# Ternary feed-forward: the multiplication by the token scale moves from GpSimd to VectorE

### What does this kernel compute?

```python
def act_quant(x):
    scale = 127.0 / jnp.clip(jnp.max(jnp.abs(x), axis=-1, keepdims=True), 1e-05)
    return jnp.clip(jnp.round(x * scale), -128, 127) / scale

def bit_linear(x, w):
    xq = x + jax.lax.stop_gradient(act_quant(x) - x)
    wq = w + jax.lax.stop_gradient(weight_quant(w) - w)
    return jnp.einsum('bsd,hd->bsh', xq, wq)

h = bit_linear(x, w1)                                   # 256 -> 1024
h = depthwise_conv1d(h.transpose(0, 2, 1), conv_w, conv_b)   # three taps along the sequence
h = jax.nn.silu(h.transpose(0, 2, 1))
return bit_linear(h, w2)                                # 1024 -> 256
```

### Which lines change?

GpSimd's block is taken out. VectorE does the same 32 multiplications, in place, inside `quantise_hidden`: chunk m+1 is multiplied right before chunk m is rounded, and chunk 0 just before chunk 1. Semaphores and their counts stay, now raised by VectorE.

```diff
-            @block.gpsimd
-            def _(pool):
-                for b in range(BATCH):
-                    pool.wait_ge(r2b_ready, b + 1)
-                    for m8 in range(HC):
-                        pool.tensor_tensor(hs[:, b % 2, m8], hs[:, b % 2, m8], r2b[:], ALU.mult).then_inc(scaled, 1)
-
             @block.vector
...
+                def scale_hidden(b, m8):
+                    v.wait_ge(r2b_ready, b + 1)
+                    v.tensor_tensor(hs[:, b % 2, m8], hs[:, b % 2, m8], r2b[:], ALU.mult).then_inc(scaled, 1)
+
                 def quantise_hidden(b, m8):
+                    if m8 == 0:
+                        scale_hidden(b, 0)
+                    if m8 + 1 < HC:
+                        scale_hidden(b, m8 + 1)
                     v.wait_ge(scaled, b * HC + m8 + 1)
                     v.tensor_scalar(q2[:, m8], hs[:, b % 2, m8], MAGIC, MAGIC, ALU.add, ALU.subtract).then_inc(q2_ready, 1)
```

### What did one profiled run look like?

How to read it: one execution, slowest core, us unless ns; L and a number is a source line. 1 busy time by engine, 2 the same in 40 slices (tenths; PEclk the granted TensorE clock), 3 DMA queues, 4 the chain that set the end, 5 groups by cost and what they waited for, 6 DMA issues and landing times. The chain is left out here.

```text
span 3086.4 us, 47125 instructions
## 1 busy us (share of the span) xinstructions
PE 2348.4 (76%) x14418; PEld 1775.1 (58%) x14418; DVE 2090.1 (68%) x3555; ACT 1084.0 (35%) x2096; POOL 617.6 (20%) x581
## 2 busy tenths in 40 slices
PE   5899444535799948861648999999846499999997
PEld 3688323431577737761535555555446388888886
DVE  5799699966699966657967777777256554545453
ACT  2455253501344422210525666665601322222221
POOL 4322022222322222202342333333100000000000
PEclk9999776767999979985978999999876599999999
DMA  3000000001000010000440111111093400000001
GB/s 114 1 0 0 28 0 0 1 23 34 11 15 15 16 62 14 17 4 20 137 124 24 50 43 43 42 43 29 18 189 99 150 15 15 15 15 17 13 14 55
DMA packets 138822, 117.60 MB, mean 38 GB/s; under 512 B 7444, under 2 KB 124052, under 8 KB 138388
## 3 DMA queue, kind: packets, MB, share of 16 engines
q1 hardware_dynamic: 138500, 115.29, 12.9%
q10 hardware_dynamic: 144, 0.00, 0.0%
HBM read 72.94 MB, written 42.21 MB: 37 GB/s over the span
## 5 line engine op out<-in xcount | busy, mean ns | idle before, releaser
L1766 DVE TENSOR_REDUCE attention_negmax<-attention_psum_a 128x2 f32<-128x1024 f32 (+3 forms) x384 | 348.3, 953 | 134.6 <-PE attention_psum_a L1679 78.8
L1802 ACT ACTIVATE attention_weights<-attention_psum_b 128x512 f32<-128x512 f32 (+3 forms) x768 | 321.4, 504 | 196.7 <-PE attention_psum_b L1705 194.7
L1705 PE MATMUL attention_psum_b<-attention_qT,attention_kT 64*128 64x512 f32 (+3 forms) x768 | 241.1, 420 | 24.3 <-ACT attention_qT L1792 12.2
L2252 ACT ACTIVATE moe_hf<-moe_psum_hidden 128x512 f32<-128x512 f32 x176 | 104.5, 599 | 316.2 <-PE moe_psum_hidden L114 305.3
L513 POOL TENSOR_TENSOR cross_l_probs<-cross_l_probs,cross_l_mx 128x1024 f32<-128x1024 f32 x64 | 129.8, 2029 | 388.1 <-DVE cross_l_mx L554 388.1
L1673 PE MATMUL attention_psum_a<-attention_kT,attention_qT 64*128 64x512 f32 (+3 forms) x768 | 183.7, 419 | 29.7 <-DVE attention_qT L1759 18.5
L1705 PEld LDWEIGHTS attention_psum_b<-attention_qT,attention_kT 64*128 64x128 f32 x768 | 119.4, 190 | 103.4 <-ACT attention_weights L1802 59.9
L1623 POOL TENSOR_SCALAR_AFFINE_SELECT attention_weights<-attention_weights 128x512 f32<-128x512 f32 x128 | 81.2, 635 | 421.0 <-ACT attention_weights L1802 419.6
L112 PE MATMUL cross_l_psum_out<-l_Bh,cross_l_ph 128*128 (+1 forms) x512 | 147.7, 288 | 5.2 <-DVE cross_l_pl L549 5.2
L1721 PE MATMUL attention_psum_pv<-attention_weights,attention_v_in 128*32 128x512 f32 (+3 forms) x1536 | 149.7, 508 | 1.5 <-POOL attention_weights L1623 1.5
L114 PE MATMUL cross_l_psum_out<-l_Bh,cross_l_pl 128*128 (+1 forms) x512 | 145.0, 283 | 0.0
(11 more groups left out here) (378 smaller groups left out, 6939.1 us busy)
## 6 DMA issues: line engine op xcount, KB each, us to landing
qkv<-qkv_out SPq DMA_DIRECT2D x32, 512.0 KB, 2.9
attention_qk_in<-qkv SPq DMA_DIRECT2D x16, 512.0 KB, 4.2
attention_v_in<-qkv SPq DMA_DIRECT2D x16, 512.0 KB, 4.2
attended<-attention_attended SPq DMA_DIRECT2D x32, 256.0 KB, 2.5
residual_attended<-attended SPq DMA_DIRECT2D x32, 256.0 KB, 10.0
residual_inverse<-inverse_sums SPq DMA_DIRECT2D x32, 256.0 KB, 8.6
xf_turned<-router_xs SPq DMA_DIRECT2D x32, 256.0 KB, 2.0
moe_xs<-xf_turned SPq DMA_DIRECT2D x8, 1024.0 KB, 6.3
```

Source lines behind the costliest of these rows:

```text
L1705: pe.matmul(bank[:, 0:cols.stop - cols.start], kT[q, k, h // 2, j * P:(j + 1) * P], qT[q, k, h // 2, cols], start=True, stop=True).then_in ...
L1766: v.tensor_reduce(nm[:, f, i, 2 * p:2 * p + 2], ring_a[x % 2][:, :, 0:n_cols], AX.X, ALU.max, negate=True)\
L1802: act.activation(pt[:, x % PT, h, lo:HALF], ring_b[(k + y) % 3][:, 0:HALF - lo], ACT.Exp).then_inc(b_read.sem, 1)
L2252: act.activation(hf[:, j % 2], hid[u % RING][:], ACT.Gelu).then_inc(act_read.sem, 1)
```

### What were the times without the change?

| what | before |
|---|---|
| median of 3 runs | 3081.87 us (3080.17 to 3091.61) |
| the profiled execution, its span | 3088.34 us, 3086.4 us |
| busy over the span: PE, DVE, ACT, POOL | 76%, 68%, 35%, 20% |
| from 430 to 490 us (round 1), busy DVE, PE, ACT, POOL | 58.66, 21.64, 23.80, 18.61 us |
| from 505 to 565 us (round 2), busy DVE, PE, ACT, POOL | 59.44, 20.32, 24.39, 18.61 us |
| the multiplications on GpSimd (line 832) | 32, mean 2545 ns |
| their starts in round 1, 2 and 4 | 438.2, 514.26 and 642.58 us |
| the running maximum on VectorE (line 891), most instances | 1.22 us |
| its two instances at 592.54 and 600.94 us | 3.21 and 3.20 us |

### What happened to the run time?

Faster: a run takes 0.75% less time than it did.

| what | before | after |
|---|---|---|
| median of 5 runs | 3082.37 us (3080.17 to 3091.61) | 3061.19 us (3055.93 to 3065.66) |
| ratio, 95% interval | 1 | 0.9925 (0.9905 to 0.9945) |
| span of the profiled execution | 3086.4 us | 3059.4 us |
| input quantisation of round 1, from its maximum to the next convolution | 23.53 us | 7.45 us |
| same stretch, round 0 | 7.45 us | 7.45 us |

The kernel became faster by 21 us of median; the ratio says 23 us, between 17 and 29. Up to the start of `rstd` the two traces differ by 24.09 us (677.17 - 653.08), of which 0.66 us were there before the change could act: the maximum in round 0 starts at 393.56 us before and at 392.90 us after. So the stage gave 23.4 us.

A forecast was written before the change was run, and what follows sets the result against it. VectorE was taken to bound the kernel where the change acts. Added multiplications, quantisation, round 3 and round 4 summed to 27.1 - 32.2 - 10.4 - 8.4 = -23.9 us, giving 3058 us, between 3049 and 3070.

The forecast's parts named there:

- That VectorE bounds the stage: Rounds 1 and 2: VectorE busy 58.66 and 59.44 of 60 us, so its gains or losses are the kernel's.
- The added work: Rounds 1 to 3: eight multiplications each on VectorE, 1.13 us apiece like the running maximum, add 27.1 us.
- The quantisation of the inputs: Rounds 1 and 2: contention with GpSimd ends, 23.53 us falls to 7.45, giving back 16.1 us each, 32.2 us.
- Round 3: Three roundings and two maxima no longer stretched by GpSimd give back 3 x 2.15 + 2 x 2.0 = 10.4 us.
- Round 4: Eight multiplications and roundings on VectorE, started at 642.5, end near 656.4 in place of 664.84, 8.4 us earlier.
- The sum: Whole kernel: 27.1 - 32.2 - 10.4 - 8.4 = -23.9 us.
- a smaller risk: Later stages, bound by TensorE at a changing clock, shift by some microseconds.
- The other side: Stretching not from GpSimd stays; only 27.1 us added and round 4's 8.4 count: about 3101 us; chance of slower 0.03.

### Why was the prediction right?

**The main cause.** The kernel became faster because GpSimd no longer multiplies while VectorE, which bounds this stage, works. In the kernel before, VectorE's roundings and scalings in SBUF and its operations with two inputs in SBUF stood while a GpSimd multiplication ran: an 8-element operation began 0.36 us after the start of a multiplication (2.36 us in the median), ended with it at about 440.60 us, and took 2.00 us in place of 0.17. With 32 idle multiplications put back on GpSimd on a tile nobody reads, the kernel took 3113.29 us against 3061.19; with no multiplications on either engine it took 3020.11, where the kernel before, measured beside these runs, took 3084.19. So taking the multiplications off GpSimd was worth 60 us (0.9805 of the time before), VectorE pays about 36.5 of them back for doing the 32 itself, and what is left is the gain. Of the 23.9 us that the rounds became shorter, 15.3 lie in rounds 1 to 3 and are these waits less the added work. The other 8.5 lie in round 4, where the roundings had followed GpSimd's multiplications one by one: there one multiplication took GpSimd 2.78 us (median) and takes VectorE 1.13 from start to start. How much of these 8.5 us is the faster engine and how much the end of the waits, no run separates.

**That VectorE bounds the stage** held. With the multiplications left out the stage ended 36.5 us earlier than in the kernel after, the full 32 x 1.13 us. The reason given, that VectorE was busy for 58.66 and 59.44 of 60 us, was weaker than it looked: an operation that waits inside itself counts as busy, and 16.1 us of the busy time of each of these rounds were such waits.

**The added work**, foreseen as 1.13 us for each multiplication and 27.1 us in rounds 1 to 3, was taken from the running maximum of the same shape. The multiplications took 1.13 us from start to start.

**The quantisation of the inputs**, from its maximum to the next convolution, foreseen to fall from 23.53 to 7.45 us in rounds 1 and 2, fell to 7.45 us in both. With the eight added multiplications the rounds became 6.99 and 6.98 us shorter, where 16.1 - 9.0 = 7.1 was foreseen.

**Round 3**, foreseen as 9.0 us of multiplications added and 10.4 us given back by three roundings and two maxima that no longer wait, changed by -1.37 us. **Round 4**, foreseen as 8.4 us shorter because VectorE multiplies faster than GpSimd, became 8.54 us shorter.

**The sum** was foreseen as -23.9 us; the four rounds give -23.9 and the stage -23.4. The median fell by 21.2 us, to 3061.19 where 3058 was foreseen and 3049 to 3070 was the range; by the ratio it is 23 us, between 17 and 29. A difference of 3 us lies within that interval. The two profiled executions differ by 27.0 us, 2.9 more than at the end of this stage; that remainder lies in later stages, which run the same instructions. Some microseconds there had been named as a smaller risk, from TensorE's changing clock. The mean granted clock of that stretch reads 0.90 in both executions, which is too coarse to tell (2.9 us are 0.12% of it), and the cause of the remainder stays open.

**The other side**, that the stretching has another cause than GpSimd and only the added work counts (3101 us), is ruled out twice: idle GpSimd work brings the stretching back, and when GpSimd did its old work some 6 us later, the quantisation took 7.45 us and the maxima and roundings behind it were stretched in its place.

**What the prediction did not say** is what sets the length of a wait and why some operations wait and others do not; it took the waits that it counted from the trace. The Trainium skill has a rule, in "SBUF — State Buffer", section "Who interferes with whom": VectorE and GpSimd share a pair of SBUF ports, which the one that comes first keeps for its whole instruction, and VectorE needs it with two inputs in SBUF, while GpSimd reads SBUF, or in a mode that uses both ports. The runs agree with it; that the scalings and roundings, with one input, ran in such a mode is not to be seen in a trace. An 8-element operation of 0.17 us took 2.00 us beside multiplications of 2.36 us, and 0.76 us beside pieces of 1.04 us. The maximum of two SBUF tiles took 3.20 us in place of 1.22. The convolutions, with one of their inputs in PSUM, took 1.28 us beside GpSimd's work as without it.

Also not said: in rounds 1 and 2 the change of engine isn't needed for the gain. With all multiplications left on GpSimd and only begun after the quantisation in these two rounds, the whole kernel took 3070.66 us, and round 1 took 46.03 us, with the multiplications on VectorE 45.95. What VectorE's own multiplying adds is in round 4, where nothing else is to be done and the slower engine was in the chain, and 1.37 us in round 3.

### What carries over to other kernels?

Work on GpSimd isn't free because it is off the critical path: ask what VectorE runs beside it, and compare the same VectorE lines in a round where GpSimd is idle with a round where it works. Here GpSimd's 24 multiplications of rounds 1 to 3 took 42.6 us from VectorE (32.2 and 10.4), 1.8 us each, and VectorE needs 1.13 for one. Where the work has to stay on GpSimd, start it when VectorE has operations with an input in PSUM to run: here the convolutions kept their 1.28 us and the 128 x 256 subtractions from PSUM their 0.75 (two of them) beside it.

### What did the runs show of the hardware?

The length of a wait was set by GpSimd's instruction and not by VectorE's. Three operations on 8 elements took 2.00, 2.02 and 2.26 us before, beside multiplications of 2.36 us, where 0.17, 0.17 and 0.23 is normal; beside multiplications of 1.89 us the first took 1.63. The reciprocal on 8 elements between them kept its 0.20.

Cutting GpSimd's instructions in half did not shorten a long row of such operations. The two engines took turns, one instruction each: with idle multiplications of half the width each wait in the quantisation was about half as long, sixteen operations waited in place of eight, and the stretch took 20.69 us against 20.68. The kernel took 3113.96 us (one run) against 3113.29. What stood in VectorE's way there was GpSimd's whole list and not the length of one instruction of it.

The turns cost GpSimd something too. Its multiplications took 2.36 us (median) beside the short operations of round 1, and 2.79 us in round 3, where they took turns with roundings of 0.69 us and maxima of 1.22.
